# Unread bf16 products on TensorE between the stages of the last pair's attention, in a two-part graph and recurrence kernel

**Profile.** One profiled execution on the slowest core, in us unless ns is written; L12 is line 12 of the kernel. 1 busy time (PEld: TensorE's weight loads), 2 busy tenths in 40 slices (PEclk: granted clock), 3 DMA queues, 4 the chain that ended last, 5 costly groups with the idle time before them and its releaser, 6 DMA issues. The chain is left out here.

```text
span 1241.6 us, 34008 instructions
## 1 busy us (share of the span) xinstructions
PE 1079.7 (87%) x10209; PEld 824.6 (66%) x10209; DVE 900.9 (73%) x3723; ACT 552.5 (45%) x1912; POOL 341.1 (27%) x344
## 2 busy tenths in 40 slices
PE   4899999999999999999999986578888888888875
PEld 2477888878888887888788685355555555555553
DVE  1687888889889888988987863366666666666665
ACT  1254555455545545554654542233333333333333
POOL 0333443354344344434434421000000000000000
PEclk9789999999999999999999998699999999999998
DMA  9010022011111201202110010000000000000000
GB/s 368 18 35 18 23 57 61 26 34 60 29 56 34 60 25 34 60 26 59 35 43 27 19 44 26 19 22 18 21 17 21 18 20 19 19 19 19 20 19 14
DMA packets 36418, 48.50 MB, mean 39 GB/s; under 512 B 3954, under 2 KB 28915, under 8 KB 35988
## 3 DMA queue, kind: packets, MB, share of 16 engines
q1 hardware_dynamic: 35364, 39.98, 11.1%
q10 hardware_dynamic: 1008, 7.94, 1.6%
HBM read 39.25 MB, written 8.65 MB: 39 GB/s over the span
## 5 line engine op out<-in xcount | busy, mean ns | idle before, releaser
L1858 PEld LDWEIGHTS bank<-h_parts,v_rec 128*128 128x128 bf16 x2304 | 75.0, 96 | 178.1 <-DVE h_parts L1733 178.0
L1858 PE MATMUL bank<-h_parts,v_rec 128*128 128x32 f16 x2304 | 100.1, 178 | 89.8 <-DVE h_parts L1733 89.8
L1842 PE MATMUL bank<-v_rec 128*128 128x384 bf16 x759 | 165.5, 327 | 0.0
L1419 PE MATMUL bank<-statesT,w_in 128*128 128x128 f32 x1152 | 149.0, 279 | 0.3 <-ACT statesT L958 0.3
L1419 PEld LDWEIGHTS bank<-statesT,w_in 128*128 128x128 f32 x1152 | 139.9, 193 | 11.5 <-issue 9.3
L1805 POOL TENSOR_TENSOR rstd<-var,root 128x1 f32<-128x1 f32 x64 | 34.7, 542 | 397.6 <-DVE var L1700 397.6
L1778 ACT ACTIVATE factor<-bank 128x32 f32<-128x32 f32 x256 | 51.1, 200 | 203.2 <-PE bank L1863 203.2
L1727 DVE TENSOR_TENSOR_SCAN cell<-factor,addend 128x64 f32<-128x64 f32 x256 | 74.8, 292 | 74.1 <-ACT addend L1780 61.8
L1203 POOL TENSOR_TENSOR shares<-expo,ssum 128x512 f32<-128x512 f32 x64 | 79.6, 1245 | 151.0 <-DVE ssum L664 147.9
L1733 DVE TENSOR_TENSOR h_parts<-o_gate,tanh_c 128x32 f16<-128x32 f32 x256 | 49.3, 193 | 76.0 <-ACT tanh_c L1784 76.0
L1834 PE MATMUL bank<-rowsT,u_rec 128*128 128x128 f32 x384 | 91.2, 321 | 0.4 <-ACT rowsT L1772 0.4
(11 more groups left out here) (228 smaller groups left out, 2514.6 us busy)
## 6 DMA issues: line engine op xcount, KB each, us to landing
dec<-decay_scratch SPq DMA_DIRECT2D x32, 261.0 KB, 3.9
adj_a<-in_adj SPq DMA_DIRECT2D x16, 512.0 KB, 4.7
adj_t<-in_adj SPq DMA_DIRECT2D x16, 512.0 KB, 4.0
x_scratch<-X SPq DMA_DIRECT2D x32, 128.0 KB, 1.9
x_in<-x_scratch SPq DMA_DIRECT2D x64, 64.0 KB, 1.8
out<-x_out SPq DMA_DIRECT2D x64, 64.0 KB
X<-in_x ACTq DMA_DIRECT2D x1, 3584.0 KB, 24.0
w_in<-in_w_in ACTq DMA_DIRECT2D x1, 2336.0 KB, 11.8
```

The source lines that it names most:

```text
L1419: last = T.matmul(psum[:, (j % KT) * 128:(j % KT + 1) * 128], w["in"][:, k, j * 128:(j + 1) * 128], statesT[:, k, :], start=(k == 0), stop ...
L1842: T.matmul(bank[6][:, C:4 * C], w["v"][:, 0, 0:F], w["v"][:, n, :], start=True, stop=True)
L1858: T.matmul(gates[q % 2][g][:, k * B:(k + 1) * B], w["v"][:, share, g * F:(g + 1) * F], h_parts[:, 0, :], start=False, stop=True, skip_grou ...
```

**Starting point.**

| what | before |
|---|---|
| time, median of 3 runs | 1247.68 us (1245.01 to 1248.84) |
| profiled execution, its own time | 1243.37 us |
| its span in the profile | 1241.6 us |
| mean granted clock of TensorE | 0.973 |
| PE busy | 1079.7 us (87%) |
| DVE busy | 900.9 us (73%) |
| ACT busy | 552.5 us (45%) |

**Task.**

```python
x = x + gnn(layernorm(x), adj)                 # messages over the adjacency matrix, relu
x = x + slice_attention_and_hydra(layernorm(x))
# graph attention, per sequence:
h = feat @ W
logits = (h @ a_1).T + h @ a_2 + (h @ a_12) @ h.T
att = softmax(where(adj > 0, leaky_relu(logits, 0.2), -9e15))
x = x + elu(feat @ W_1 + (att @ feat) @ W_2)   # feat = layernorm(x)
# recurrence over the 256 tokens, all 32 sequences at once:
#   i = sigmoid(xi + h V_i); g = tanh(xg + h V_c); o = sigmoid(xo + h V_o)
#   c = h*c + i*g;  h = o*tanh(c)
x = x + hs
```

**Modification.** A helper in `graphs` issues n products of 128x384 in bf16 into bank 0, for the last pair only. It is called ahead of norm (14), bilinear (2), each of weights0 and weights1 (9), ahead of out (2), and behind out (30): 66 products in all. Their result is read by nobody. Ahead of the first there is a wait for the bf16 operand.

```diff
+                def keep_running(i, n):
+
+                    if isinstance(i, int) and i == NP - 1:
+                        for k in range(n):
+                            T.matmul(bank[0][:, 0:3 * F], w["v"][:, 0, 0:F], w["v"][:, k % 3, :], start=True, stop=True)
+
...
                 def att_norm(i):
+                    if isinstance(i, int) and i == NP - 1:
+                        pe.wait_ge(split, 6)
+                    keep_running(i, 14)
                     rows_transposed("att", i, 1, ("att_dve", "mixed"))
 
                 def att_bilinear(i):
                     if isinstance(i, int) and i == 0:
                         pe.wait_ge(ready, READY["att"])
+                    keep_running(i, 2)
                     pe.wait_ge(*s["att_act"].at("rowsT", i))
...
                 def att_weights(b):
                     def stage(i):
+                        keep_running(i, 9)
                         pe.wait_ge(*s["att_act"].at(f"exp{b}", i))
...
                 def att_out(i):
+                    keep_running(i, 2)
                     pe.wait_ge(*s["att_act"].at("weightsT1", i))
...
                     last.then_inc(*att.give("out"))
+                    keep_running(i, 30)
```

**Effect.** New time over old: 0.9967, so close to no change.

| what | before | after |
|---|---|---|
| time, median | 1245.59 us (1243.90 to 1248.84, 9 runs) | 1241.82 us (1239.39 to 1243.73, 9 runs) |
| ratio, after to before | | 0.9967, 95% interval 0.9955 to 0.9978 |
| profiled execution, its own time | 1243.37 us | 1243.32 us |
| its span | 1241.6 us | 1241.5 us |
| mean granted clock of TensorE | 0.973 | 0.978 |

The medians are 3.8 us apart, and the ratio says 4.1 us (2.7 to 5.6). Three runs of before stood behind the figure known at first, nine stand behind this one. The two profiled executions are equal in time, though: the profiled execution of after is its second slowest of nine, and that of before, 1243.37 us, is faster than each of the 64 timed ones of that kernel in this study (1243.43 us at least).

A forecast was written before the change was run, and what follows sets the result against it. The prediction took the last pair's attention and hand-over, where nothing overlaps, as the path the change acts on; half-clock time of 0.5, 1.5, 1.7 and 0.5 us returned sums to 4.2, giving 1243.6 us, range 1241.0 to 1247.3.

The forecast's parts named there:

- faster by over 0.3%: Whole kernel: outcome given a chance of 0.52, beside 0.42 for within 0.3% and 0.06 for slower.
- What comes back is half-clock time on the path: Last pair's attention: TensorE stages on the path return to full clock, giving 4.2 us in all.
- four terms: Last pair's attention: row transposes 0.5 us, output product 1.5, bilinear product to first logits 1.7, last weights transposes 0.5.
- that from the bilinear product to the first logits: Last pair's attention: TensorE took 5.9 us where its four groups take 4.2 at full clock, giving 1.7.
- the products as placed would hold the clock through every gap: Gaps before attention stages: 14 products take 2.2 us of the 4.68 us wait; all four terms counted at full clock.
- The fillers delay nothing: Waits before attention stages: 14 products take 2.2 us under 4.68, nine take 1.4 and end before the exponentials.
- The recurrence gets nothing: Behind the 30 products: recurrence starts at half clock again, gaining nothing; starting at full clock would give another 1 us.
- The strongest other side: Attention and block end: fillers at half clock, the 30 taking 9.6 us, delay both; about 1249.5 us; slower had chance 0.06.

**Why the prediction was right, and where a step of it failed.**

The main cause of the gain is half-clock time taken off the last pair's attention by the products between its stages. With these alone, and the 30 behind the output left out, the kernel kept a ratio of 0.9974 (0.9964 to 0.9984), against 0.9967 (0.9955 to 0.9978) of the whole change. In that run's trace the stretch from the end of the work before the last pair's attention to the recurrence's first transpose is 32.3 us, where it was 35.5 in the kernel before, and 35.8 in the trace of a kernel with only the 30, which had run alike up to this stretch.

- **The forecast was 1243.6 us from 1247.68, a ratio of 0.9967, and the measured ratio is 0.9967.** The median came out lower, 1241.82, because nine runs put the kernel before at 1245.59. That the ratios agree to the last digit is in part luck: the forecast added up a case in which every gap is held, and the trace of the change shows another. The 52% chance of faster by over 0.3% leaned the right way, though the interval still holds gains of 0.22%.
- **"What comes back is half-clock time on the path", 4.2 us in four terms: right in mechanism, and near in size where the clock is held throughout.** With the gaps filled nearly whole (27, 4, 16 and 16 products in place of 14, 2, 9 and 9), the clock stayed at 1.00 from the transposes to the output product and the stretch became 4.5 us shorter: 2.5 us up to the first logits, for which 2.2 were forecast, and 2.0 behind them, for which 2.0 were. The term that was small is that from the bilinear product to the first logits, 5.97 us before and 3.95 here: 2.0 us in place of 1.7. With the 66 instructions kept but eight columns wide, so that TensorE hardly worked, the gain was gone (1.0006, 0.9997 to 1.0015). So neither the instruction count nor their place in the program did it.
- **That the products as placed would hold the clock through every gap: this step failed.** The prediction counted the length of the first 14 against the gap (2.2 us in 4.68) and added up all four terms as if the clock would stay up. In the trace of the change it fell behind the first 14 products, in the 2.40 us of idle time left, and the transposes took 1.11 us as before; it fell again as the output product began, which took 3.54 us against 3.56. That execution gained 0.5 us in the stretch, nearly all of it in the last transposes. Where the same fillers ran without the 30, the output product did take 2.05; the 30 stand behind it, so they aren't the reason, and the executions differ. A likely reading is that the mean gain is one over executions in which the clock is held here or there. That is not shown, and how often each happens isn't known, since each kernel left one trace.
- **A mechanism not foreseen: the clock comes back earlier.** With the products ahead of norm and bilinear alone, the transposes took 1.12 us, at half clock, but the clock rose in time for the value projections (1.97 us for the eight against 3.41 with the other group alone). This group gave 3.0 us (1.6 to 4.4), and that ahead of the weights and the output 1.0 (0.4 slower to 2.2 faster). The prediction had given 2.2 and 2.0, and both intervals hold that.
- **The fillers delay nothing: right.** Idle time of 2.40 us behind the 14 ahead of norm, and of 1.2 and 1.4 behind the nines ahead of the weights, remained in the trace of the change. The 30 took 5.23 us, not 4.8, and ended over 5 us before TensorE was next needed.
- **The recurrence gets nothing: right in result, not in its reason.** With the 30 products behind the output alone the ratio was 1.0006 (0.9995 to 1.0017). The prediction had the clock fall about 4 us after the last work. In the change it stayed at 0.96 to 1.00 over the 5.4 us of idle time up to 794 us, and was at 0.50 from 794 on, when the recurrence's first product ran; in the trace with the gaps filled nearly whole it was down earlier (0.64 in the stretch 792 to 794). So the 30 can bridge the hand-over, and the recurrence's first products still run at half clock: its first transpose took 0.44 or 0.45 us with them and without.
- **The strongest other side, that fillers at half clock would hold up the stages and the end of the block, did not happen** in any trace. Its condition was not met either: the long groups ahead of the stages ran at full clock in every trace. The 27 products ahead of norm took 4.55 us and ended 0.29 us before the transposes began; at half clock they would take about twice that, an estimate from this row, and would hold the transposes up.

The Trainium skill, TensorE: Matmul & The Clock Gate, section "What's actually happening", says that the window in which the clock gate's monitor looks at activity is "free-running — it doesn't reset when your kernel starts", and that runs of one kernel differ by it. The traces fit this, though they don't show that it is the reason. The same four transposes near the start, in code that no kernel here changed, took 0.60 us in the trace before, as at full clock, and 1.06 in that of the kernel with only the fillers ahead of norm and bilinear, as at half. Timeline of TensorE, before and then that kernel:

```profile
49.40 0.60 PE L1285 MATMUL bank<-consts,rows_gnn 128*128 128x128 f32 x4
```

```profile
49.48 1.06 PE L1285 MATMUL bank<-consts,rows_gnn 128*128 128x128 f32 x4
```

In the attention, too, it fell at other stages from trace to trace.

**What to carry to other kernels.**

Where a pipeline drains into a chain with a gap before each TensorE stage, compare the stages' durations with the same rows of the full pipeline: the difference is what the clock costs there, here 4.5 us, and unread products in the gaps can return it, here 4.1 us by the ratio (2.7 to 5.6). Look at the idle time that such fillers leave: the clock fell over 2.40 us of it and was held in the one trace where 0.35 us or less was left ahead of each stage. That fuller gaps also give a better time was not shown (1240.93 us against 1241.82 without the 30, intervals that overlap). Put fillers only ahead of work whose duration depends on the clock: the 30 behind the output gave nothing. A single trace can't tell whether it paid, since the clock falls elsewhere in the next execution. Time many runs, align the traces at the last common event, and compare, where there are such, two traces that ran alike up to it.

**What the runs showed of the hardware.**

- In the trace of the change the clock fell between 762 and 764 us although TensorE had worked without a break from 755.01 to 761.13 us, and the wait that followed was 2.40 us in all. It also fell as work began: the output product ran into 0.55 at 780 us, after stretches of two microseconds that were 0.95, 1.17 and 1.07 us busy, with no wait over 1.41 us.

```profile
774.00:776.00 2.00, 0.95 (x7) 0.78 (x8) 0.42 (x1) 1.48 (x5) 0.00 (x0) 1.00 0.00 0
776.00:778.00 2.00, 1.17 (x8) 0.49 (x5) 1.22 (x6) 0.57 (x3) 0.00 (x0) 1.00 0.00 0
```

- Two traces of kernels with the same code up to the last pair stood 4.0 us apart within the first 123 us, as much as the whole effect, and kept that distance over the next 607 us.
- In code that no kernel here changed, the clock also fell at different stages of the pair before the last. Its output product took 3.49 us in the trace before and 2.05 in that with the fillers between the stages alone, where the clock fell some 6 us later, during the gate's output product (5.47 us in place of 3.84).

```profile
742.52 3.49 PE L1586 MATMUL bank<-vals,attT 128*128 128x128 f32 x16 [1.28 <-ACT attT L958]
```

```profile
743.74 2.05 PE L1598 MATMUL bank<-vals,attT 128*128 128x128 f32 x16 [1.28 <-ACT attT L958]
```

- The record of the granted clock can miss a fall. In the kernel with only the fillers ahead of norm and bilinear it reads 1.00 from 30 to 50 us, where the products run as slowly as at 0.50 in the trace before (2.07 us for the same pair of 128x512 products in both). Durations of like products decide; all readings of the clock in the attention above have theirs beside them.
